# Cross-attention, feed-forward and late attention over 16 batches: where the high and low parts of K are made, and the order around the late scores

### Which function is being tuned?

```python
# layer 0: 8 heads of 16, keys and values from ctx (120 rows), queries from x (512 rows), 16 batches
Qh = (Q @ W_q).reshape(b, lq, H, DK)
Kh = (K @ W_k).reshape(b, lk, H, DK)
Vh = (V @ W_v).reshape(b, lk, H, DV)
scores = jnp.einsum('bqhd,bkhd->bhqk', Qh, Kh) * scale
attn = jax.nn.softmax(scores, axis=-1)
ctx = jnp.einsum('bhqk,bkhd->bqhd', attn, Vh).reshape(b, lq, H * DV)
X = Q + ctx @ W_o
h = jax.nn.relu(X @ w1.T + b1)
x = h @ w2.T + b2 + X
# layer 1, with the same ctx as keys and values
weights = jax.nn.softmax(jnp.einsum('brd,bfd->brf', x, ctx), axis=-1)
out = x + jnp.einsum('brf,bfd->brd', weights, ctx)
```

### Which lines change?

K's parts are made once, in the filling part: ScalarE rounds a group of batches, VectorE subtracts, and both parts go to DRAM. A later step fetches them with six transfers into the rows of `k_stack` where they belong, as soon as the scores of the batch before have been multiplied. `round_k`, `split_k` and `build_k` of each later batch are gone. The maxima lie in 8 columns, not in the last 8 of 104. The late scores run through all four chunks, and of q's four chunks one stands ahead of the late transposes and three behind them; before, one stood among the late scores, one ahead of the transposes and two behind.

```diff
-        neg_max = sb("neg_max", [PART, TILES, STACK_MAX])
+        neg_max = sb("neg_max", [PART, TILES, HEADS])
...
-        k_kept = nc.dram_tensor("k_kept", (BATCHES, PROJ, KEYS), fp32, kind="Internal").ap()
+        k_kept = nc.dram_tensor("k_kept", (2, BATCHES, PROJ, KEYS), fp32, kind="Internal").ap()
...
             def load_k(n):
-                sp.wait_ge(k_built, 2 * n)
-                sp.dma_start(k_raw[0:PAIR_ROWS, :, :], k_kept[bass.ds(n, 1)].rearrange("o (pair r) k -> r (o pair) k", r=PAIR_ROWS)).then_inc(k_loaded, 16)
+                sp.wait_ge(score_mm, HEADS * n)
+                stack = k_stack[:, :, :].bitcast(fp32).rearrange("r (pair odd) k -> r odd pair k", odd=2)
+                for rows, part in enumerate((0, 0, 1)):
+                    for odd in range(2):
+                        first_row = rows * PAIR_ROWS + odd * HEAD_DIM
+                        sp.dma_start(stack[first_row:first_row + HEAD_DIM, odd, :, :],
+                                     k_kept[part, bass.ds(n, 1)].rearrange("o (pair odd d) k -> odd d (o pair) k", odd=2, d=HEAD_DIM)[odd]
+                                     ).then_inc(k_loaded, 16)
...
-                if has_early and has_next and has_late:
-                    build_k(a + 1)
...
-            def round_k(n):
-                act.wait_ge(k_loaded, 16 * n)
-                nc.scalar.copy(k_parts[0:PAIR_ROWS, :, :], k_raw[0:PAIR_ROWS, :, :]).then_inc(k_rounded, 1)
...
-            def copy_group_k(g):
+            def round_group_k(g):
                 act.wait_ge(group_k_mm, g + 1)
...
                 width = len(GROUPS[g]) * KEYS
-                nc.scalar.copy(k_home[g][:, 0:width], late[0][:, 0:width]).then_inc(group_k_copied, 1)
+                nc.scalar.copy(k_hi_home[g][:, 0:width], late[0][:, 0:width]).then_inc(group_k_rounded, 1)
...
-            def split_k(n):
-
-                dve.wait_ge(k_rounded, n + 1)
-                nc.vector.tensor_tensor(k_parts[2 * PAIR_ROWS:STACK, :, :], k_raw[0:PAIR_ROWS, :, :], k_parts[0:PAIR_ROWS, :, :].bitcast(fp32), SUB)
-                nc.vector.tensor_copy(k_parts[PAIR_ROWS:2 * PAIR_ROWS, :, :].bitcast(fp32),
-                                      k_parts[0:PAIR_ROWS, :, :].bitcast(fp32)).then_inc(k_split, 1)
+            def split_group_k(g):
+                dve.wait_ge(group_k_rounded, g + 1)
+                width = len(GROUPS[g]) * KEYS
+                nc.vector.tensor_tensor(k_lo_home[g][:, 0:width], late[0][:, 0:width], k_hi_home[g][:, 0:width].bitcast(fp32), SUB).then_inc(group_k_split, 1)
...
-                if has_next and has_late:
-                    split_k(a + 1)
                 if has_late:
                     for c in range(CHUNKS):
                         out(c)
...
                 if not has_late:
-                    split_k(a + 1)
+                    split_group_k(2)
                     split_q(a + 1)
+                    split_group_k(3)
...
                     if i == 0:
-                        pe.wait_ge(k_built, 2 * a + 2)
+                        if has_late:
+                            pe.wait_ge(k_loaded, 6 * 16 * a)
+                        else:
+                            pe.wait_ge(k_built, 2)
...
-                        last = nc.tensor.transpose(evens[0:STACK_MAX, t * PART:(t + 1) * PART], neg_max[:, t, :], ident[:, :])
+                        last = nc.tensor.transpose(evens[0:HEADS, t * PART:(t + 1) * PART], neg_max[:, t, :], ident[:, :])
...
-                    late_scores(range(3))
-                    if has_next:
-                        project_q(a + 1, range(1))
+                    late_scores(range(CHUNKS))
...
-                if has_late:
-                    late_scores(range(3, CHUNKS))
                 for c in range(CHUNKS):
                     project_out(c)
...
                 if has_next and has_late:
-                    project_q(a + 1, range(1, 2))
+                    project_q(a + 1, range(1))
                 if has_late:
                     late_transpose()
                 if has_next and has_late:
-                    project_q(a + 1, range(2, CHUNKS))
+                    project_q(a + 1, range(1, CHUNKS))
```

More of the change, by code:

```diff
@@ L86, in cross_attention_ffn_attention @@
         early_keysT = sb("early_keysT", [PART, CHUNKS, KEYS])
-        k_raw = early_keysT
         late_keysT = sb("late_keysT", [PART, CHUNKS, KEYS])
@@ L133, in cross_attention_ffn_attention @@
                      [hT[:, 0, 0:CHUNKS * KEYS], hT[:, 1, 0:CHUNKS * KEYS], late_keysT[:, :, :].rearrange("p c k -> p (c k)")]]
-        k_home = [attnT[:, 0:CHUNKS * KEYS], x1T[:, 0, 0:CHUNKS * KEYS], x1T[:, 1, 0:CHUNKS * KEYS],
-                  late_probs[:, :, :].rearrange("p t k -> p (t k)")]
+        k_hi_home, k_lo_home = [hT_hi[:, g, :] for g in range(4)], [hT_lo[:, g, :] for g in range(4)]
         v_home = [[keys[0][:, :], keys[1][:, :]], [x2T[0:KEYS, 0, :], x2T[0:KEYS, 1, :]],
@@ L176, in cross_attention_ffn_attention @@
         group_v_mm = sem("group_v_mm")
-        group_k_copied = sem("group_k_copied")
+        group_k_rounded = sem("group_k_rounded")
+        group_k_split = sem("group_k_split")
         group_v_copied = sem("group_v_copied")
         max_rows_set = sem("max_rows_set")
-        neg_max_cleared = sem("neg_max_cleared")
         wq_split = sem("wq_split")
@@ L264, in keep_k @@
             def keep_k(g):
-                sp.wait_ge(group_k_copied, g + 1)
+                sp.wait_ge(group_k_split, g + 1)
                 size = len(GROUPS[g])
-                sp.dma_start(k_kept[GROUPS[g].start:GROUPS[g].stop].rearrange("b r k -> r b k"),
-                             k_home[g][:, 0:size * KEYS].rearrange("r (b k) -> r b k", k=KEYS)).then_inc(group_k_kept[g], 16)
+                for part, home in enumerate((k_hi_home[g], k_lo_home[g])):
+                    sp.dma_start(k_kept[part, GROUPS[g].start:GROUPS[g].stop].rearrange("b r k -> r b k"),
+                                 home[:, 0:size * KEYS].bitcast(fp32).rearrange("r (b k) -> r b k", k=KEYS)).then_inc(group_k_kept[g], 16)
             def keep_v(g):
@@ L311, in _ @@
             keep_v(0)
-            sp.wait_ge(group_k_kept[0], 16)
+            keep_k(1)
+            sp.wait_ge(group_k_kept[0], 32)
             load_k(1)
-            keep_k(1)
             keep_v(1)
@@ L326, in _ @@
             for g in range(1, len(GROUPS)):
-                sp.wait_ge(group_k_kept[g], 16)
+                sp.wait_ge(group_k_kept[g], 32)
                 sp.wait_ge(group_v_kept[g], 32)
@@ L371, in _, with build_first_k @@
             pool.wait_ge(max_rows_set, 1)
-            def build_k(n):
-                pool.wait_ge(k_split, n + 1)
+            def build_first_k():
+                pool.wait_ge(k_split, 1)
                 stack = k_stack[0:STACK, :, :].rearrange("r (pair odd) k -> r pair odd k", odd=2)
@@ L379, in build_k @@
                     nc.gpsimd.tensor_tensor(stack[:, :, odd, :], k_parts[:, :, :].bitcast(fp32), rows, MULT).then_inc(k_built, 1)
-                    pool.wait_ge(k_built, 2 * n + odd + 1)
-            build_k(0)
+                    pool.wait_ge(k_built, odd + 1)
+            build_first_k()
             def split_x(n, p):
@@ L414, in step @@
                     pool.wait_ge(keys_split, b + 1)
-                if not has_late:
-                    build_k(a + 1)
                 if has_early:
@@ L492, in _ @@
             copy_first_v()
-            copy_group_k(0)
+            round_group_k(0)
             act.wait_ge(w1_loaded, 16)
@@ L505, in relu @@
                     act.wait_ge(up_mm, CHUNKS * b + c + 1)
+                    if first:
+                        act.wait_ge(group_k_kept[c], 32)
                     if first and c == 0:
@@ L517, in stack_maxima @@
                         nc.scalar.copy(q_stack[STACK:STACK_MAX, 2 * half:2 * half + 2, :],
-                                       evens[STACK:STACK_MAX, :].unsqueeze(1).to_broadcast([HEADS, 2, QUERIES])).then_inc(max_stacked, 1)
+                                       evens[0:HEADS, :].unsqueeze(1).to_broadcast([HEADS, 2, QUERIES])).then_inc(max_stacked, 1)
                 def exp(i):
@@ L567, in step @@
                     if not has_late:
-                        copy_group_k(1)
+                        round_group_k(1)
                     for i in range(4, HEADS):
@@ L575, in step @@
                         round_w2(c)
-                    copy_group_k(2)
+                    round_group_k(2)
                 if has_late:
@@ L582, in step @@
                 if not has_late:
-                    round_k(a + 1)
                     stack_q(a + 1)
                     copy_group_v(2)
-                    copy_group_k(3)
+                    round_group_k(3)
                 if not has_early:
@@ L609, in _ @@
         def _(dve):
-            nc.vector.memset(neg_max[:, :, :], 0.0).then_inc(neg_max_cleared, 1)
-            dve.wait_ge(neg_max_cleared, 1)
             dve.wait_ge(wq_split, 1)
@@ L663, in maxima @@
```

(18 more changed lines are left out.)

### What did one profiled run look like?

How to read it: one execution, slowest core, us unless ns; L and a number is a source line. 1 busy time by engine, 2 the same in 40 slices (tenths; PEclk the granted TensorE clock), 3 DMA queues, 4 the chain that set the end, 5 groups by cost and what they waited for, 6 DMA issues and landing times.

```text
span 732.9 us, 10864 instructions
## 1 busy us (share of the span) xinstructions
PE 700.3 (96%) x3708; PEld 557.1 (76%) x3708; DVE 495.8 (68%) x770; ACT 375.1 (51%) x728; POOL 234.1 (32%) x194
## 2 busy tenths in 40 slices
PE   5999999999999999999999999999999999999996
PEld 5898777777877777787777778777777877777786
DVE  5475776858678685867868587685858768584723
ACT  5666354555535456553545655355564535556231
POOL 2761323434133343413334341333424133340300
PEclk9999999999999999999999999999999999999998
DMA  9632030400303030030303003030300303020101
GB/s 319 245 112 94 21 132 8 141 12 26 120 20 131 7 133 18 15 130 20 131 7 121 30 13 131 20 131 7 112 34 19 131 20 131 8 85 1 43 30 58
DMA packets 28927, 54.39 MB, mean 74 GB/s; under 512 B 7258, under 2 KB 16106, under 8 KB 26730
## 3 DMA queue, kind: packets, MB, share of 16 engines
q1 hardware_dynamic: 28473, 53.34, 21.6%
q10 hardware_dynamic: 432, 0.77, 0.3%
HBM read 34.56 MB, written 19.54 MB: 74 GB/s over the span
## 4 chain that ended last, share of the span: by engine, by line
PE 81%; DVE 9%; issue 5%; ACT 3%; DMA 1%; DVEq 0%; ACTq 0%
PE late L828 15%; PE late L830 14%; PE late L829 14%; PE late L1019 8%; PE early L914 4%; PE early L933 4%; DVE outT L735 3%; DVE q_stack L643 3%; DVE k_parts L628 2%; PE early L828 2%; PE early L830 2%; PE early L829 2%; PE evens L945 2%; PE odds L945 2%; PE late L866 2%
## 5 line engine op out<-in xcount | busy, mean ns | idle before, releaser
L388 POOL TENSOR_TENSOR xT_lo<-xT,xT_hi 128x512 fp32r<-128x512 f32 x60 | 75.6, 1290 | 222.8 <-DVE xT_hi L658 222.8
L420 POOL TENSOR_TENSOR x1T_lo<-x1T,x1T_hi 128x512 fp32r<-128x512 f32 x64 | 89.0, 1420 | 160.0 <-ACT x1T_hi L555 160.0
L828 PE MATMUL late<-x1T_hi,w1T_hi 128*128 128x512 f32 x256 | 103.9, 406 | 16.0 <-DVE outT L735 16.0
L510 ACT ACTIVATE hT<-late,b 128x512 f32<-128x512 f32 x64 | 44.0, 688 | 121.7 <-PE late L830 121.4
L829 PE MATMUL late<-x1T_lo,w1T_hi 128*128 128x512 f32 x256 | 100.9, 394 | 0.0
L830 PE MATMUL late<-x1T_hi,w1T_lo 128*128 128x512 f32 x256 | 100.9, 394 | 0.0
L828 PE MATMUL late<-hT_hi,w2T_hi 128*128 128x512 f32 (+1 forms) x248 | 98.7, 398 | 0.0
L830 PE MATMUL late<-hT_hi,w2T_lo 128*128 128x512 f32 (+1 forms) x248 | 97.3, 392 | 0.0
L829 PE MATMUL late<-hT_lo,w2T_hi 128*128 128x512 f32 (+1 forms) x248 | 96.8, 390 | 0.0
L669 DVE TENSOR_TENSOR hT_lo<-hT,hT_hi 128x512 fp32r<-128x512 f32 x64 | 44.0, 687 | 74.2 <-ACT hT_hi L511 74.2
L675 DVE SCALAR_TENSOR_TENSOR x2T<-late,b,x1T 128x512 f32<-128x512 f32 (+1 forms) x62 | 44.7, 720 | 57.6 <-PE late L830 57.6
(11 more groups left out here) (186 smaller groups left out, 1353.2 us busy)
## 6 DMA issues: line engine op xcount, KB each, us to landing
outT_dram<-outT SPq DMA_DIRECT2D x64, 256.0 KB, 2.2
xT<-xT_dram SPq DMA_DIRECT2D x15, 1024.0 KB, 5.6
late_keysT<-ctxT_dram SPq DMA_DIRECT2D x17, 240.0 KB, 2.5
keys<-ctx_dram SPq DMA_DIRECT2D x16, 240.0 KB, 3.3
v_ones<-v_kept SPq DMA_DIRECT2D x15, 120.0 KB, 2.1
x1T<-ctxT_dram SPq DMA_DIRECT2D x6, 240.0 KB, 6.0
xT<-xT_dram SPq DMA_DIRECT2D x4, 256.0 KB, 7.3
x2T<-w1T_dram SPq DMA_DIRECT2D x1, 1024.0 KB, 8.6
```

Source lines behind the costliest of these rows:

```text
L388: nc.gpsimd.tensor_tensor(xT_lo[:, c, :], xT[p][:, c, :], xT_hi[:, c, :].bitcast(fp32), SUB).then_inc(x_split, 1)
L420: nc.gpsimd.tensor_tensor(x1T_lo[:, c, :], x1T[:, c, :], x1T_hi[:, c, :].bitcast(fp32), SUB).then_inc(x1_split, 1)
L510: nc.scalar.activation(hT[:, c % 2, :], late[c % 2][:, :], ACT.Relu, bias=b1[:, c:c + 1])
L828: nc.tensor.matmul(out, w_hi, m_hi, start=first and n == 0, stop=False)
```

### What were the times without the change?

| what | value |
|---|---|
| median of three executions | 734.78 us (732.68 to 734.86) |
| the profiled execution: its own time | 734.66 us |
| its span | 732.9 us |
| TensorE matmuls, busy | 700.3 us (96%) |
| VectorE, busy | 495.8 us (68%) |
| ScalarE, busy | 375.1 us (51%) |
| GpSimd, busy | 234.1 us (32%) |
| chain that ended last | TensorE 81%, VectorE 9%, issue 5%, ScalarE 3% |
| granted TensorE clock, mean | 0.994 |

### What was predicted before the run?

The prediction took TensorE to bound the kernel, with one regular sizeable wait, for VectorE. 734.8 - 18.5 (that wait) - 4 (small gaps) + 1 (filling part) = 713 us, range 709 to 718.

### Faster or slower?

The edit saved 4.0% of the run time.

The changed kernel takes 705.52 us (703.26 to 705.95, four executions), beside 734.82 us for the kernel before (four executions as well, on the same chip): a ratio of 0.960, 95% interval 0.957 to 0.963. It is 29.3 us faster. The profiled spans are 703.3 and 732.9 us.

What follows compares the result with a forecast made beforehand.

Steps and rivals of the forecast that it cites:

- The main cause, as forecast: End of each step: `up(0)` waits for VectorE's `out(0)`, held by `split_k` and ScalarE's rounding of K; 14 waits, 16.0 us.
- The 1.32 us a step forecast for this wait: Between last output matmul and `up(0)`: starts 1.55 us apart, neighbours 0.23; removing K's work gives 14 x 1.32 = 18.5 us.
- about 0.3 us a step, an estimate, for the small gaps at the ranks and ahead of the output: TensorE's small gaps, filled by the earlier q split and the third q chunk behind the transposes: 4 us gained.
- loses perhaps 1 us: Filling part: VectorE gains four subtractions, one ahead of the first x1, costing perhaps 1 us.
- The late scores run through without a new wait: Late scores: last chunk moves 0.7 us forward, yet x2 and the attention's split are ready before W_o; no sizeable new wait.
- The six fetches: K's transfers in each step: more than half a step to land; coming late, over 1.5 us a step, about 738 us.
- The smaller maxima: Late transposes, made smaller by the change: claimed to bring almost nothing.
- 2.6 us for K's subtraction and copy: VectorE's `split_k`, from 307.03 to 309.6 us in the step shown: taken to hold `out(0)` and be removed by the change.

### Why was the prediction wrong?

The prediction said 713 us, range 709 to 718; the kernel takes 705.5 us. The direction and the mechanism held, the size of one term did not.

**The main cause, as forecast.** TensorE waited in each of 14 steps for VectorE's first late addition, which stood behind K's rounding on ScalarE and K's split on VectorE. The changed kernel has none of that in its steps. Of 2.05 us saved per step, 1.43 us lie in the output stretch, from the first output matmul to the next step's first feed-forward matmul `up(0)` (4.23 to 2.80 us). With ScalarE's rounding and VectorE's split put back alone, on tiles that nobody reads, the changed kernel took 723.3 us; with K's work left in its old form and only TensorE's order changed it took 723.4 us. So beside the new order that chain is worth 18 us of the 29. The new order by itself gives 0.69 us a step, as it lets the chain start three q matmuls earlier; once the chain is gone it gives only 0.27 us (707.2 us with the old order). The 1.32 us a step forecast for this wait stand in the trace: 1.55 us between two starts, and 0.23 after.

**The step that failed: "about 0.3 us a step, an estimate, for the small gaps at the ranks and ahead of the output".** It counted 4 us; beside the 1.32 us the runs show 0.73 us a step, 10.2 us over 14. Two gaps were closed, 0.18 us ahead of the output (by the new order: with the old order it was back) and 0.25 us ahead of the ranks, the products that give the maxima (by K's work leaving VectorE: with only the order changed it stayed). And behind each of the three stops, the big one too, the next start had come 0.10 us late. By stretches, the late scores up to the output gave 0.18, the output 1.32 + 0.11, `up(0)` 0.34 and the ranks 0.10. The gaps and two of the late starts could be read ahead of the change, from starts that lie more than 0.23 us apart: 0.41 ahead of the output, 0.48 ahead of the ranks, and 0.33 behind the matmul that follows a stop. I had looked for waits, and the view of waits names only two, 0.5 us in all, for the ranks.

Where the 0.10 us comes from is open. The weight loads in the trace before show when it arises: in the stream each load starts with the matmul ahead of its own (the one at 310.81 us with the matmul at 310.81), but the load behind the stopped matmul of 310.48 starts at 310.58. The Trainium skill, "TensorE: Matmul & The Clock Gate", section "Step-by-step: what each phase is for", says that TensorE pulls the loading of the next weights ahead of matmuls under way; no run here separates that as the reason for the 0.10 us.

**The filling part: "loses perhaps 1 us".** It lost 0.25 us, in the first `up(0)` (2.99 to 3.24 us). From the first rank to that `up(0)` it took 34.91 us before and 34.90 after: VectorE's four subtractions fell where it had room.

**What no term held.** TensorE began its ranks 1.06 us earlier, at 17.34 and not 18.40 us. That isn't the change's doing but the luck of the profiled execution: the new order alone on the kernel before began them at 17.47 us, and two kernels whose start is that of the changed kernel, with K's rounding and split put back in later steps, at 17.94 and, GpSimd's work cut as well, 18.45 us. Without this 1.06 us the kernel would still lie below the range, at some 706.6 us.

**What held.** The late scores run through without a new wait. The six fetches were done in 4.3 us: issued from 275.3 to 277.8 us, landed 1.8 us after each, for ranks at 300.6. The smaller maxima brought nothing: the transposes hold TensorE for 0.36 us in a step as before, though a load of their weights fell from 0.13 to 0.09 us.

**What the prediction took for granted.** The right wait does not make 2.6 us the price of the work. The prediction read 2.6 us for K's subtraction and copy from the rows and asked no further. They are so long only beside GpSimd's subtraction for x1. With rounding and split put back on unread tiles and GpSimd's subtraction cut to 8 of 512 columns, the two took 1.05 us and the kernel 704.8 us, beside 723.3 us with the subtraction whole. So the 18 us were not the price of K's split in that place, but of its meeting GpSimd there.

### What carries over to other kernels?

Compare starts, and not waits alone: on an engine that works without a break, a start later than the pace can be a gap to count, and the first one behind a stop is a part of it. Not each late start is one. Behind a row of 120-column matmuls the first of 512 columns starts 0.04 us after the last and the next 0.32 us after it, together nearly the pace (0.11 and 0.23), and this stands in the kernel after too (288.88, 288.92 and 289.23 us). So count those behind which some engine's work is late. Two gains that act on one chain don't add: here K's work taken out of the steps gave 1.78 us a step by itself, the new order 0.69, and both together 2.05. When an instruction on the critical chain takes longer than its twin elsewhere in the same trace, look at what the neighbouring engine does meanwhile before its work is moved away.

### What did the hardware show?

VectorE and GpSimd held each other up. VectorE's 32x480 fp32 copy took 0.40 us with GpSimd idle and 1.40 us beside its subtraction. The 32x480 subtraction took 0.65 us alone, 1.16 us beside GpSimd where it had waited for ScalarE, and 0.72 us where it had not and began 0.8 us earlier in its step. It was held in both places, only not as long: its end followed the end of the GpSimd subtraction that was under way. These are GpSimd's, with VectorE's split alone put back, and with ScalarE's rounding too:

```profile
294.57 1.29 POOL L423 TENSOR_TENSOR x1T_lo<-x1T,x1T_hi 128x512 fp32r<-128x512 f32 x1
```

```profile
301.99 1.28 POOL L423 TENSOR_TENSOR x1T_lo<-x1T,x1T_hi 128x512 fp32r<-128x512 f32 x1
```

In the first kernel VectorE's subtraction began at 295.66 us, 0.20 before GpSimd's ended at 295.86; in the second it began at 302.63, 0.65 before GpSimd's ended at 303.27. In both it ended 0.52 us behind GpSimd's end, and in all 14 steps of each kernel that has K's split beside GpSimd's whole subtraction 0.51 to 0.52 us. The copy ended 0.26 to 0.27 us behind the end of GpSimd's next subtraction. That one took 1.70 us and not 1.29, so GpSimd was held as well; its mean was 1.42 us before and 1.33 us after. All this agrees with the Trainium skill, "SBUF — State Buffer", section "Who interferes with whom": a copy that uses both of VectorE's port pairs, and an instruction with two inputs in SBUF, contend with GpSimd, and who holds the shared ports holds them for a whole instruction.

At the very start TensorE's matmuls of 512 columns came 0.43 us apart, and 0.23 us from some moment on that varied between kernels: 10.6 us after, 13.3 us before, 10.8 with the new order alone on the kernel before, 13.5 with GpSimd's work cut. The granted clock reads 1.00, which is 2.4 GHz, in the rows of all that time, although the first pace fits the lower level (512 columns at 1.2 GHz are 0.43 us). The last of these kernels starts with the same program as the kernel after, and began its ranks 1.1 us later: the moment shifts a run by about 1 us, whatever the change.
